# Four-layer graph network: the first attention layer's weights and values as float32r high and low parts

**Trace summary.** How to read it: one execution, slowest core, us unless ns; L and a number is a source line. 1 busy time by engine, 2 the same in 40 slices (tenths; PEclk the granted TensorE clock), 3 DMA queues, 4 the chain that set the end, 5 groups by cost and what they waited for, 6 DMA issues and landing times.

```text
span 819.6 us, 13258 instructions
## 1 busy us (share of the span) xinstructions
PE 761.0 (93%) x3654; PEld 562.4 (69%) x3654; DVE 616.0 (75%) x1585; ACT 566.1 (69%) x1229; POOL 242.7 (30%) x299
## 2 busy tenths in 40 slices
PE   5899999999999999999988899999599999999985
PEld 3666766766666658887446577568478778878774
DVE  2667777778777866777678977635789898898994
ACT  6877686777778675666836923821598888888873
POOL 0110000000000000000114542553357868686752
PEclk7899999999999999999998999999899999999998
DMA  8432010110000000000000000010000111010001
GB/s 296 201 104 76 2 52 0 51 51 26 0 0 0 1 0 1 0 0 1 1 1 0 1 2 0 26 52 0 2 26 18 48 39 51 13 52 14 27 14 38
DMA packets 22973, 26.43 MB, mean 32 GB/s; under 512 B 1168, under 2 KB 18832, under 8 KB 22928
## 3 DMA queue, kind: packets, MB, share of 16 engines
q1 hardware_dynamic: 22928, 25.90, 9.3%
HBM read 17.50 MB, written 4.19 MB: 26 GB/s over the span
## 4 chain that ended last, share of the span: by engine, by line
PE 34%; DVE 12%; ACT 7%; issue 6%; POOL 3%; ACTq 0%; DVEq 0%; POOLq 0%
PE psS L1104 7%; PE psO L670 6%; PE psS L1189 6%; PE psT L603 3%; PE psS L1135 3%; ACT H L1297 2%; DVE arena L790 2%; DVE arena L797 2%; PE psS L622 2%; PE psB L587 1%; ACT arena L1299 1%; POOL arena L1041 1%; PE psT L1114 1%; POOL arena L1001 1%; POOL spare L1059 1%
## 5 line engine op out<-in xcount | busy, mean ns | idle before, releaser
L330 PE MATMUL psO<-arena 128*128 128x512 f32 x256 | 120.2, 593 | 0.0
L670 PE MATMUL psO<-arena 128*128 128x256 f32 x496 | 117.3, 379 | 0.0
L437 ACT COPY arena<-psT 128x512 f32<-128x512 f32 x128 | 68.9, 591 | 60.4 <-PE psT L314 60.4
L670 PEld LDWEIGHTS psO<-arena 128*128 128x128 f32 x496 | 89.9, 190 | 12.5 <-issue 2.9
L508 DVE SCALAR_TENSOR_TENSOR arena<-psS,G 128x1024 f32<-128x1024 f32 x64 | 77.8, 1216 | 23.3 <-PE psS L281 22.5
L797 DVE CUSTOM_DVE_ANT_0 arena<-arena,G 128x1024 f32<-128x1024 f32 x64 | 92.6, 1447 | 0.0
L694 ACT ACTIVATE arena<-arena,negmax 128x1024 f32<-128x1024 f32 x64 | 74.4, 1162 | 25.9 <-DVE negmax L797 25.5
L967 POOL TENSOR_SCALAR negmax<-rowmax 128x1 f32<-128x1 f32 x64 | 12.3, 193 | 263.2 <-DVE rowmax L514 263.2
L514 DVE CUSTOM_DVE_ANT_0 arena<-psS,arena 128x1024 f32<-128x1024 f32 x64 | 78.4, 1225 | 11.2 <-DVE arena L508 8.7
L603 PE MATMUL psT<-ident,arena 128*128 128x128 f32 x512 | 67.7, 275 | 13.6 <-ACT arena L747 12.3
L603 PEld LDWEIGHTS psT<-ident,arena 128*128 128x128 f32 x512 | 57.9, 141 | 27.6 <-issue 11.3
(11 more groups left out here) (190 smaller groups left out, 1509.3 us busy)
## 6 DMA issues: line engine op xcount, KB each, us to landing
arena<-xt_dram SPq DMA_DIRECT2D x8, 512.0 KB, 4.0
X<-adj_dram SPq DMA_DIRECT2D x4, 1024.0 KB, 10.4
X<-adjt_dram SPq DMA_DIRECT2D x4, 1024.0 KB, 12.3
X<-x_dram SPq DMA_DIRECT2D x8, 512.0 KB, 4.2
arena<-X SPq DMA_DIRECT2D x8, 512.0 KB, 2.9
out_dram<-arena SPq DMA_DIRECT2D x16, 256.0 KB, 2.3
wl2S<-wl_dram SPq DMA_DIRECT2D x1, 192.0 KB, 9.0
w1tS<-w1t_dram SPq DMA_DIRECT2D x1, 128.0 KB, 10.7
```

The source lines that it names most:

```text
L330: mm = nc.tensor.matmul(psO[:], hN[:, q, m, 0:C], PT[:, hq, m, :], start=(m == 0), stop=(m == NT - 1))
L437: nc.scalar.copy(PT[:, hq, half * HT:(half + 1) * HT, j * P:(j + 1) * P], v4(psT[half][:])).then_inc(A["pt_done"], 1)
L670: mm = nc.tensor.matmul(o, hN[:, q, m, 0:C], PT[:, pair // 2, m, pair % 2 * 2 * P:(pair % 2 + 1) * 2 * P], start=(m == 0), stop=(m == NT - 1))
```

**Starting point.**

| what | value |
|---|---|
| time, median of 3 (lowest, highest) | 821.6 us (821.5, 822.63) |
| profiled execution: own time, span | 821.34 us, 819.6 us |
| granted TensorE clock, mean | 0.978 of full speed |
| busy, share of the span | PE 93%, VectorE (DVE) 75%, ScalarE (ACT) 69%, GpSimd (POOL) 30% |
| VectorE's two passes over a tile in layer one, mean | 1216 ns and 1225 ns |
| ScalarE's exponential of a tile, and one of its two copies to `PT`, mean | 1165 ns, 591 ns |
| aggregation of layer two starts (chain of waits) | 307.79 us |

**Task.**

```python
def _L0_gnn_ref(inputs, graph, W, b_lin, b):          # B, N, C = 8, 1024, 128
    h = jnp.einsum('bnc,cd->bnd', inputs, W) + b_lin
    scores = jnp.einsum('bnd,bmd->bnm', h, h) * graph[None, :, :]
    scores = jnp.where(scores == 0.0, NEG, scores)
    attention = jax.nn.softmax(scores, axis=2)
    return jnp.einsum('bnm,bmd->bnd', attention, h) + b
...
x = _layernorm(x + _L0_gnn_ref(x, adj, L0_gnn_W, L0_gnn_b_lin, L0_gnn_b), axis=-1)
x = _layernorm(x + _L1_gnn_ref(x, adj, ...), axis=-1)   # A_hat = dinv (adj + I) dinv, batch norms, two linear maps
x = _layernorm(x + _L2_gnn_ref(x, L2_gnn_W, adj, L2_gnn_bias), axis=-1)
x = _layernorm(x + _L3_gnn_ref(x, adj, L3_gnn_W, L3_gnn_a), axis=-1)
```

**Change tried.** The exponentials are turned as before and copied to `P32`, in full float32. GpSimd then makes a rounded float32r copy (high) and the difference (low) of every tile; for tile 7 of a batch ScalarE makes the high copy from PSUM. The values `h` are split as well: high by ScalarE, low by VectorE. A quad's value product is now 8 x 3 float32r matmuls, two column blocks in each of four steps, starting one step later than before (r = 6). The masked scores overwrite `T0` in place of a buffer `U` of their own, ScalarE negates the maximum in place of GpSimd, and the input of the next batch has one buffer instead of two. The low part of the first quad lies where tiles 0 to 3 of `AT` lay; these are held as bfloat16 until the last batch, and GpSimd writes them back and adds the diagonal at the end. Four of the eight casts of the adjacency mask move from ahead of batch 0 into it, the casts of `AT` into batches 0 and 1. The first aggregation of layer two is divided: tiles 4 to 7 of `AT` come ahead of the last value product, tiles 0 to 3 behind it. Residual and norm of a half batch come later, the second half's norm two batches behind.

```diff
 def first_pe(pe):
+                    if k.cur and r >= 6 or k.prev and r <= 5:
+                        u = (r - 6) % NT
+                        quad, part = u // 4, u % 4
+                        bb, q = (b, p) if r >= 6 else (b - 1, 1 - p)
+                        if part == 0:
+                            pe.wait_ge(A["split_ok"], bb * NT + 4 * quad + 4)
...
+                        high, low = hsplit[q][:, 0], hsplit[q][:, 1]
+                        for m in (2 * part, 2 * part + 1):
+                            ph, pl = PS[quad][0][:, m, :], PS[quad][1][:, m, :]
+                            nc.tensor.matmul(psO[:], high[:, m, :], ph, start=(m == 0), stop=False)
+                            nc.tensor.matmul(psO[:], high[:, m, :], pl, start=False, stop=False)
+                            mm = nc.tensor.matmul(psO[:], low[:, m, :], ph, start=False, stop=(m == NT - 1))
...
-                        for m in (2 * j, 2 * j + 1):
-                            mm = nc.tensor.matmul(psO[:], hN[:, q, m, 0:C], PT[:, hq, m, :],
-                                                  start=(m == 0), stop=(m == NT - 1))
 def first_act(act):
+                            if t in HIGH_ON_ACT:
+                                nc.scalar.copy(PS[t // HT][0][:, ms, cols_n], v4(psT[half][:]))
+                            nc.scalar.copy(P32[:, t % 2, ms, :], v4(psT[half][:])).then_inc(A["pt_done"], 1)
...
+                        nc.scalar.activation(negmax[:, i:i + 1], rowmax[:, i:i + 1], ACT.Copy,
+                                             scale=-1.0).then_inc(A["nm_ok"], 1)
...
+                    if k.index == 0 and r < HT:
+                        g_tile(HT + r)
+                    if k.index == 0 and r >= HT:
+                        adjt_tile(r - HT)
+                    if k.index == 1 and r < HT:
+                        adjt_tile(r + HT)
 def first_dve(dve):
+            def values(b, q, half):
+                ts = slice(half * HT, (half + 1) * HT)
+                dve.wait_ge(A["hn_hi"], b * 2 + 1 + half)
+                nc.vector.scalar_tensor_tensor(hsplit[q][:, 1, ts, :], v4(psB[:]), 1.0 / DOWN,
+                                               hsplit[q][:, 0, ts, :].bitcast(F32), ALU.mult,
+                                               ALU.subtract).then_inc(A["hn_ok"], 1)
 @block.gpsimd
+            def split(k, r):
+                high, low = (PS[r // HT][part][:, :, r % HT * P:(r % HT + 1) * P] for part in range(2))
+                full = P32[:, r % 2]
+                if r % HT == 0 and k.prev:
+                    pool.wait_ge(A0["pv_done"], k.b * 2 - 1 + r // HT)
+                pool.wait_ge(A0["pt_done"], (k.b * NT + r) * 2 + 2)
+                alone(pool)
+                if r not in HIGH_ON_ACT:
+                    nc.gpsimd.tensor_scalar(high, full, 1.0, 0.0, ALU.mult, ALU.add).then_inc(A0["high_ok"], 1)
+                    pool.wait_ge(A0["high_ok"], k.b * (NT - len(HIGH_ON_ACT)) + r + 1 - sum(t < r for t in HIGH_ON_ACT))
                     alone(pool)
-                    nc.gpsimd.tensor_scalar(negmax[:, i:i + 1], rowmax[:, i:i + 1], -1.0, 0.0, ALU.mult,
-                                            ALU.add).then_inc(A0["nm_ok"], 1)
...
+                nc.gpsimd.tensor_tensor(low, full, high.bitcast(F32), ALU.subtract).then_inc(A0["split_ok"], 1)
...
+            pool.wait_ge(A0["pv_done"], 2 * B - 1)
+            for t in range(HT):
+                nc.gpsimd.tensor_scalar(AT[:, t, :], at_short[t], 1.0, 0.0, ALU.mult, ALU.add).then_inc(full_ok, 1)
+                pool.wait_ge(full_ok, t + 1)
+                alone(pool)
+                a_plus_i(t)
 @block.tensor
+            l0(end, range(2))
+            pe.wait_ge(alo_ok, 1)
+            pe.wait_ge(tri_ok, HT)
+            neighbours(0, range(HT, NT), HT, HT - 1)
+            l0(end, range(2, 7))
+            pe.wait_ge(w1_ok, 2)
+            pe.wait_ge(tri_ok, NT)
+            neighbours(0, range(HT), HT, HT - 1)
```

More of the change, by code:

```diff
@@ L56, in after, with deep_batches @@
     body(Batch(count, count // 2, 0, count))
+def deep_batches(eng, count, body):
+    before(eng, count, body)
+    for b in range(2):
+        body(Batch(b, 0, b, count))
+    with eng.Fori(0, (count - 4) // 2) as i:
+        body(Batch(i * 2 + 2, i + 1, 0, count))
+        body(Batch(i * 2 + 3, i + 1, 1, count))
+    for b in range(count - 2, count):
+        body(Batch(b, b // 2, b % 2, count))
 def for_batches(eng, count, body):
@@ L82, in graph_layers @@
         AT = sb("AT", [P, NT, N], F32R)
+        PH = sb("PH", [P, NT, HN], F32R)
         agHL = sb("agHL", [P, 2, N], F32R)
         G = sb("G", [P, NT, N], BF16)
+        with nc.sbuf_tensor("at01", [P, 2, N], BF16) as at01:
+            pass
         dinvb = sb("dinvb", [P, N])
@@ L116, in graph_layers @@
         rstdg, nbiasg = sb("rstdg", [P, 2, 4 * NT]), sb("nbiasg", [P, 2, 4 * NT])
+        with nc.sbuf_tensor("FR_and_4", [P, 5 * N], F32), nc.sbuf_tensor("at23", [P, 2, N], BF16) as at23:
+            pass
         with nc.sbuf_tensor("spare", [P, 4, N], F32) as spare:
@@ L282, in scores, with h_back, back @@
                 mm.then_inc(A["scores_done"], 1)
-            def body(k):
+            def h_back(half):
+                for t in range(half * HT, half * HT + HT):
+                    mm = nc.tensor.transpose(psB[:, t % HT * P:(t % HT + 1) * P], hT32[:, t * P:(t + 1) * P], ident[:])
+                mm.then_inc(A["hn_ps"], 1)
+            def back(b, h):
+                pe.wait_ge(A["ot_done"], b * 2 + h + 1)
+                for t in range(HT):
+                    tr = nc.tensor.transpose(psB[:, t * P:(t + 1) * P], OT0[:, h, t * P:(t + 1) * P], ident[:])
+                tr.then_inc(A["back_done"], 1)
@@ L285, in body @@
+            def body(k, steps=range(NT)):
                 b, p = k.b, k.p
-                for r in range(NT):
+                for r in steps:
                     s = b * NT + r
-                    if k.index == B and r == 1:
+                    if k.index == B and r == 0:
                         pe.wait_ge(dinv_ok, 1)
+                        pe.wait_ge(A["w_done"], B * NT)
                         for t in range(NT):
-                            tr = nc.tensor.transpose(psS[0][:, t * P:(t + 1) * P],
+                            tr = nc.tensor.transpose(psS[1][:, t * P:(t + 1) * P],
@@ L335, in body @@
[L335 to L343, removed]
+                    if k.prev and r == 3:
+                        if k.nxt:
@@ L344, in body @@
                             pe.wait_ge(h32_ok, b * 2 + 4)
                         else:
[L346 to L350, removed]
+                            pe.wait_ge(A["y0_ok"], b * 2 - 2)
+                        back(b - 1, 0)
@@ L351, in body @@
+                    if k.prev and r == 6:
+                        if k.nxt:
+                            pe.wait_ge(A["hn_ok"], b * 2 + 4)
+                        else:
+                            pe.wait_ge(A["y0_ok"], b * 2 - 1)
+                        back(b - 1, 1)
                     if not k.nxt:
                         continue
-                    if r in (3, 4):
+                    if r in (0, 1):
                         if k.index == -1:
                             pe.wait_ge(w0_ok, 2)
[L356 to L360, removed]
+                        if r == 0:
+                            pe.wait_ge(A["x_in"][0], b * 16 + 32)
+                            if k.cur:
@@ L367, in body @@
                         pe.wait_ge(h32_ok, b * 2 + 4)
-                        if r == 7:
+                        if r == 5:
                             pe.wait_ge(A["hn_ok"], b * 2 + 3)
                         elif k.prev:
[L371 to L374, removed]
@@ L409, in ln_exp, with norm @@
                                      scale=-0.5).then_inc(A["lnexp_done"], 1)
-            def body(k):
+            def norm(b, h):
+                act.wait_ge(A["newt_done"], b * 2 + h + 1)
+                alone(act)
+                for t in range(HT):
+                    n = nc.scalar.activation(xrow(b, h * HT + t), Y0[:, h, t, :], ACT.Identity,
+                                             bias=nbias[:, h, t:t + 1], scale=rstd[:, h, t:t + 1])
+                n.then_inc(A["norm_done"], 1)
@@ new lines, in adjt_tile, with g_tile @@
+            def adjt_tile(t):
+                act.wait_ge(at_in[t // 2], 16)
+                nc.scalar.activation(at_short[t] if t < HT else AT[:, t, :], X[:, t].rearrange("p t c -> p (t c)"),
+                                     ACT.Copy, accum_out=deg[:, 1, t:t + 1]).then_inc(at_cast, 1)
+            def g_tile(t):
+                act.wait_ge(g_in[t // 2], 16)
+                if t == 0:
+                    act.wait_ge(setup_ok, 3)
+                nc.scalar.activation(G[:, t, :], X[:, t].rearrange("p t c -> p (t c)"), ACT.Identity,
+                                     bias=one[:], scale=-1.0, accum_out=deg[:, 0, t:t + 1]).then_inc(g_cast, 1)
@@ L412, in body @@
```

(78 more changed lines are left out.)

220 lines of the change are left out of this document (109 added, 111 removed).

**After the run.** The edit cost 2.3% of the run time.

The changed kernel takes 840.25 us (median of 4; 839.66 to 841.62) against 821.55 us before: a ratio of 1.0228, 95% interval 1.021 to 1.0245. The change makes the kernel 18.7 us slower.

What follows compares the result with a forecast made beforehand. The prediction took TensorE as the first layer's limit, with all four engines within a tenth of each other after the change. Savings of 15 + 3 + 2 = 20 us gave 802 us, between 790 and 822.

Steps and rivals of the forecast that it cites:

- TensorE is the limit, and six products at the scores' pitch save 22 us: First layer's value product: six float32r products (1.38 us) replace four float32 passes (1.72 us), saving 22 us over 64 tiles.
- the sum of 0.34 us per tile: First layer, TensorE: six products at 0.23 us each instead of four passes lasting 1.72 us save 0.34 us per tile.
- GpSimd's split takes some 3.8 us per tile, beside a TensorE tile of 4.1: First layer, GpSimd: copy 1.17 us, subtraction 2.37 us and waits make some 3.8 us, against TensorE's new 4.1 us tile.
- estimated at 3.9 us per tile: First layer: VectorE with the low values, and ScalarE with negated maximum and every eighth high copy, each take 3.9 us per tile.
- About 15 us remain: First layer: a quarter to a third of the 22 us comes back as waits, leaving about 15 us.
- The strongest way to the other side: First layer: VectorE slows GpSimd's subtraction, 5.3 us per tile, GpSimd the limit, about 872 us; slower overall was given 0.19.
- Four casts fewer ahead of the first tile give 3 us: Kernel start: four of the eight adjacency casts leave the way to the first tile, saving about 3 us.
- Half of the first aggregation fills the wait at the end of the layer, 2 us: First layer's end: half of the first aggregation fills the wait for the layer's last rows, saving about 2 us.
- the two ends: Start and end of the first layer: casts moved (about 3 us) and aggregation divided (about 2 us), 5 less together.

**Why the prediction was wrong.**

The forecast was 802 us, 20 us faster; the kernel took 840.25 us, 18.7 us slower. The main cause is the split of the softmax weights into a high and a low part: with the split left out, and the six products, the split values and the border to layer two as in the change, the kernel took 0.9913 of the time before (812.6 us), and with it 1.0228, a difference of 26 us. Most of it goes with a hold on VectorE. While GpSimd's copy or subtraction runs, VectorE's instructions that read two tensors in SBUF (and a one-input operation on eight columns) do not finish: the low part of `h` for the scores, 128x512, rose from 0.75 to 2.14 us, the first operation of a layer norm's refinement, on four columns, from 0.16 to 0.84 us, and VectorE from 26.64 to 32.30 busy us in a window of 35 us. With GpSimd's instructions replaced by fills, which read nothing, these two took 0.75 and 0.15 us and the kernel 1.0029 of the time before: 16 us of the 26. That all 16 are the hold is not shown, since the fills occupied GpSimd 21.94 and the split 26.42 of 35 us. The other 10 us lie between the fills and no split at all, and the stretches of the two traces divide them: about 5.3 us in seven batches, 1.4 in the last, 3.6 behind the last scores. In the batches TensorE waits for no fill; it waits 0.97 us in each for ScalarE, which makes two more copies there for the split of tile 7. Behind the last scores VectorE waits 10.22 instead of 6.74 us for GpSimd, which writes the adjacency back only behind its last split.

Point by point:

- *TensorE is the limit, and six products at the scores' pitch save 22 us.* The size was right. The six products take 1.48 us in place of 1.72, the first score product behind them is followed by the next after 0.23 us in place of 0.32, and with the split left out a batch takes 32.82 us against 35.29 before; the sum of 0.34 us per tile gives 32.6.
- *GpSimd's split takes some 3.8 us per tile, beside a TensorE tile of 4.1.* Its own time was right (1.07 and 2.40 us with 0.18 between). The step that failed is to treat it as work beside the others: the engines were compared by their own work alone. VectorE, estimated at 3.9 us per tile, came to 32.30 us and eight pauses of 0.19 us in 35 us, about 4.3 us per tile; beside the fills the same work took some 3.7 us. (ScalarE, estimated at 3.9 as well, was busy 27.69 of 35 us, about 3.5 us per tile.) *About 15 us remain*, with a quarter to a third coming back as waits, became 0.5 us in the first seven batches: the last batch's first scores lie 244.63 us behind the first scores before, 244.09 us after.
- *The strongest way to the other side is that VectorE slows GpSimd's subtraction.* Right pair of engines, wrong victim. The subtraction took 2.40 us, as undisturbed; VectorE was held. The forecast took its price from the last layer, where both engines are held in turn: GpSimd's residual addition took mostly 2.2 us (1.26 us at best), and VectorE's pass with two SBUF inputs rose beside it from 1.23 to 2.04 us.
- *Four casts fewer ahead of the first tile give 3 us.* The first scores came 2.65 us later, at 16.63 us, since the turning of both halves of the first batch's values, with VectorE's low part between them, now stands ahead of them on TensorE. Without the split they came at 16.34 us, so this loss is not the split's.
- *Half of the first aggregation fills the wait at the end of the layer, 2 us.* The last batch took 6.3 us more and the way from the last scores to the end of the aggregation 9.1 us more. The degrees and their roots come earlier in the last batch and the scaled low rows now lie in it, beside the split, and they are all short operations of VectorE that can be held. VectorE also waited 3.5 us for a logarithm on ScalarE and 9.52 us for GpSimd to write back two adjacency tiles. Bringing the low rows and the scale row's copy behind the last tile gave only some 2.6 us, since the low rows then took 7.30 us behind the subtractions; with the degrees moved back too the kernel took 1.0333. With two copies in place of the subtraction that same order gave about 6 us more. Without the split the last batch took 30.1 us, as before, with the border's order unchanged; the way from the last scores to the end of the aggregation still took 96.8 us against 93.7 before, with VectorE waiting 6.74 us for the adjacency. So the 2 us of gain were a loss of some 3 us even there, and the two ends, forecast as a gain of 5 us, cost about 5.5 us without the split. That is most of why the kernel without it gains 7 us and not 20.

The Trainium skill, SBUF — State Buffer, section Who interferes with whom, states that a VectorE instruction with two SBUF inputs contends with a GpSimd instruction that reads SBUF but not with one that only writes it, that VectorE's two-port modes contend as well, and that whoever issues first has the shared ports for the whole instruction while the other is blocked. The traces agree: held operations on four and eight columns end within 0.04 us of GpSimd's, passes with one input in PSUM keep their 1.22 us, and fills hold neither of the two groups. A fill did hold a one-input operation on eight columns for 0.98 us instead of 0.17, as the two-port modes would; that this operation ran in one is not shown.

What stays open: how the 26 us divide exactly between the hold, the length of the split and ScalarE's two extra copies, none of which was taken out alone, and what a split of the same products without GpSimd's reads would cost; the latter was not tried.

**What to carry to other kernels.**

Before work is given to an idle GpSimd, list the VectorE instructions beside it that read two SBUF tensors: each can wait as long as the GpSimd instruction lasts, and a 4-column step can wait as long as a 512-column one. The passes with an input in PSUM were not held here, so giving such steps an input in PSUM, or moving the reading off GpSimd, are the things to try; neither was tried with the kernel's values kept. Cutting GpSimd's instruction shortens the hold but lengthens the work, 2.4 to 3.0 us here for four quarters, and gained nothing. In a profile look for it in the mean time of instructions whose size has not changed, since the hold showed here as busy time and in no list of waits. Then look at what the work added elsewhere: two copies on ScalarE in front of a step that TensorE waits for cost TensorE 0.97 us in every batch of the kernel with fills.

**What the runs showed of the hardware.**

- The hold lasts to the end of the running GpSimd instruction: a product on 128x8 took 2.34 us and ended at 298.71 us, GpSimd's at 298.68 us. With GpSimd's work in quarters the 128x512 step fell from 2.14 to 0.84 us.
- A one-input operation of VectorE on 128x8 was held too, to 2.18 us by a GpSimd subtraction and to 0.98 us by a fill, which reads nothing. Not every one is: a reciprocal on 128x8 that began at 163.87 us in the changed kernel, inside a subtraction (162.33 to 164.72 us), took 0.20 us. GpSimd's one-input copies hold as well: beside them the 128x512 step took 1.08 us, and 0.75 us beside fills.
- On GpSimd a subtraction of 1024 columns took 2.40 us, a copy 1.05 to 1.08 us, a fill 0.955 us, and a subtraction of 256 columns 0.74 to 0.78 us rather than a quarter of 2.40.
